# A third PSUM bank for the expert outputs, centering in the bank of the sums, and one pair sum moved from GpSimd to VectorE

**Trace summary.** The page is one execution under the profiler, slowest core; times in us unless marked ns, Lnnn a source line. Parts: engine busy times, 40 slices in busy tenths (PEclk is TensorE's granted clock), DMA queues, the critical chain, the costliest instruction groups (busy, mean ns, idle before and its releaser), DMA issues.

```text
span 990.7 us, 14612 instructions
## 1 busy us (share of the span) xinstructions
PE 910.3 (92%) x4644; PEld 318.9 (32%) x4644; DVE 646.5 (65%) x1237; ACT 552.3 (56%) x736; POOL 453.7 (46%) x411
## 2 busy tenths in 40 slices
PE   7678996879999899989999999998998899999997
PEld 3333332323333333323332333333332233333332
DVE  5458644856478665786559764686647966776565
ACT  4445663546645566556655566556664555555553
POOL 0432476226572286523783256632756229432322
PEclk9879997989999999999999999999999999999999
DMA  6048776298767777596786887667775967758640
GB/s 167 3 114 208 156 167 157 75 215 199 162 154 167 188 178 170 127 216 164 166 180 141 191 201 156 151 149 188 180 166 132 200 140 160 159 135 201 156 113 19
DMA packets 52929, 155.21 MB, mean 157 GB/s; under 512 B 25712, under 2 KB 41592, under 8 KB 45944
## 3 DMA queue, kind: packets, MB, share of 16 engines
q1 hardware_dynamic: 52856, 154.31, 67.9%
HBM read 138.78 MB, written 15.50 MB: 156 GB/s over the span
## 4 chain that ended last, share of the span: by engine, by line
PE 44%; POOL 19%; issue 17%; DVE 13%; DMA 4%; ACT 1%; POOLq 0%; SPq 0%; DVEq 0%; ACTq 0%
PE y L1142 18%; PE z L1000 18%; POOL r L525 5%; DVE wy L741 5%; POOL wy L557 5%; POOL xs L551 4%; POOL r L499 3%; DMA vt<-v_rows 3%; DVE x L822 3%; DMA wb<-w_rows 1%; DVE xs L883 1%; PE misc L1036 1%; PE z L1128 1%; PE misc L1039 1%; PE misc L1074 1%
## 5 line engine op out<-in xcount | busy, mean ns | idle before, releaser
L575 ACT ACTIVATE g<-z,b1t 128x896 f32<-128x896 f32 x448 | 432.7, 1004 | 322.2 <-PE z L1000 321.9
L741 DVE SCALAR_TENSOR_TENSOR wy<-y,b2t,wb 128x448 f32<-128x448 f32 x448 | 303.1, 679 | 287.3 <-PE y L1142 282.2
L1142 PE MATMUL y<-g,w 128*64 128x448 f32 x1792 | 396.8, 558 | 12.7 <-DVE wy L741 12.4
L1000 PE MATMUL z<-xs,w1c 64*128 64x448 f32 x1792 | 402.8, 568 | 2.5 <-ACT g L575 2.5
L557 POOL TENSOR_TENSOR wy<-wy 128x448 f32<-128x448 f32 x168 | 212.0, 1265 | 391.2 <-DVE wy L741 390.2
L1000 PEld LDWEIGHTS z<-xs,w1c 64*128 64x128 f32 x1792 | 155.5, 187 | 245.5 <-issue 181.9
L822 DVE TENSOR_TENSOR x<-x,wy 128x448 f32<-128x448 f32 x280 | 179.4, 641 | 18.1 <-POOL wy L557 17.9
L1142 PEld LDWEIGHTS y<-g,w 128*64 128x64 f32 x1792 | 110.5, 137 | 247.8 <-issue 159.9
L499 POOL TENSOR_TENSOR r<-vt,neg_half 128x14 f32<-128x14 f32 (+2 forms) x28 | 66.3, 2372 | 30.4 <-DMA vt<-v_rows 30.4
L525 POOL TENSOR_TENSOR r<-vt,neg_half 128x14 f32<-128x14 f32 (+2 forms) x28 | 71.0, 2536 | 1.1
L551 POOL TENSOR_TENSOR xs<-x,rb 128x448 f32<-128x448 f32 x49 | 55.6, 1144 | 5.1 <-DMA rb<-r_rows 5.1
(11 more groups left out here) (140 smaller groups left out, 382.5 us busy)
## 6 DMA issues: line engine op xcount, KB each, us to landing
wb<-w_rows SPq DMA_DIRECT2D x108, 896.0 KB, 10.4
x<-in_x_dram SPq DMA_DIRECT2D x56, 224.0 KB, 4.8
rb<-r_rows SPq DMA_DIRECT2D x28, 448.0 KB, 5.3
out_dram<-x SPq DMA_DIRECT2D x56, 224.0 KB, 7.9
rb<-r_rows SPq DMA_DIRECT2D x28, 336.0 KB, 5.2
wb<-w_rows SPq DMA_DIRECT2D x12, 224.0 KB, 4.3
v_rows<-vr SPq DMA_DIRECT2D x56, 7.0 KB
v_rows<-vr SPq DMA_DIRECT2D x56, 5.2 KB
```

The lines of the kernel that those rows point to most:

```text
L575: nc.scalar.activation(g[:, m % GBUF, :, :], z[:, m % 2, :, 0:N], ACT.Gelu, bias=b1t[:, e:e + 1]).then_inc(gelu_done, 1)
L741: nc.vector.scalar_tensor_tensor(out=wy[:, e, :], in0=y[:, e % 2, 0:N], scalar=b2t[:, e:e + 1], in1=wb[:, j % WBUF, e, :], op0=ALU.add, op ...
L1000: last = nc.tensor.matmul(z[:, s % 2, i, 0:N], w1c[part, e, :], xs[part, r % XBUF, k, :], start=True, stop=True)
L1142: last = nc.tensor.matmul(y[i * C:(i + 1) * C, s % 2, 0:N], w2[:, e, :], g[:, s % GBUF, i, :], start=True, stop=True)
```

**Starting point.**

| what | value |
|---|---|
| time, median of 3 runs (lowest to highest) | 997.92 us (991.99 to 998.75) |
| profiled execution: its time, its span | 992.83 us, 990.7 us |
| TensorE matmul (PE) busy | 910.3 us, 92% |
| VectorE (DVE) busy | 646.5 us, 65% |
| ScalarE (ACT) busy | 552.3 us, 56% |
| GpSimd (POOL) busy | 453.7 us, 46% |

**Reference program.**

```
x  = x + gate(ln_c(x))                   # gate: masked FFT -> sum over pixels -> 2 small layers -> sigmoid
t  = tokens of x                         # 16 x 3136 tokens of 64 channels
n  = ln_t(t)
probs = softmax(n @ gate_w + gate_b)     # 8 experts
cw = probs where it is one of the top 2, else 0
out = sum over e of cw[:, e] * (gelu(n @ W1[e] + b1[e]) @ W2[e] + b2[e])     # 64 -> 128 -> 64
t  = t + out
```

**Change tried.**

`y` gets three banks instead of two, and the instruction that writes `y` of slot s waits for the product of slot s - 3 instead of s - 2. The bank comes from `cen`; centering of rounds 2 and later now writes into `misc`, between its other users. GpSimd adds two pairs of a chunk's products (experts 0+1 and 2+3) instead of three, and VectorE joins six tiles per chunk instead of five. The table of slots is laid out anew: `LEAD` is 108 instead of 106, users of `misc` stand in different even slots, and second-half work of a round is moved.

```diff
-SUMMED = (1, 3, 5)
-JOINS = (1, 3, 6, 5, 7)
-JOIN_AT = (7, 9, 10, 11, 12)
+SUMMED = (1, 3)
+JOINS = (1, 4, 3, 5, 6, 7)
+JOIN_AT = (7, 8, 9, 10, 11, 12)
...
-LEAD = 106
+LEAD = 108
+YBUF = 3
...
-SECOND_LATER = 6
...
             at["load", r, k] = t0 + 2 * k
-            at["center1", r, k] = t0 + 13 + 2 * k
-            at["norm1", r, k] = t0 + 41 + 2 * k
-            at["add1", r, k] = t0 + 58 + 2 * k
-            at["square2", r, k] = t0 + (54 + k if k < 4 else 56 + k)
-            at["norm2", r, k] = t0 + 81 + k
-        for name, when in (("total", 54), ("hidden", 55), ("out", 56), ("gate", 57)):
+            at["center1", r, k] = t0 + (14 + 2 * k if k < 4 else 16 + 2 * k)
+            at["norm1", r, k] = t0 + 42 + 2 * k
+            at["add1", r, k] = t0 + 62 + 2 * k
+            at["square2", r, k] = t0 + (56 + k if k < 4 else 59 + k)
+            at["norm2", r, k] = t0 + 83 + k
+
+        for name, when in (("total", 55), ("hidden", 58), ("out", 60), ("gate", 61)):
             at[name, r, 0] = t0 + when
-        for name, when in (("var1", (20, 26)), ("vstore1", (21, 27)), ("vload1", (24, 29)), ("pow1a", (29, 31)),
-                           ("pow1b", (30, 32)), ("rstore1", (33, 35)), ("repeat1", (34, 36)),
-                           ("var2", (59, 63)), ("vstore2", (60, 64)), ("vload2", (63, 67)), ("combine", (70, 74)),
-                           ("pow2a", (71, 75)), ("pow2b", (72, 76)), ("rstore2", (74, 78)), ("repeat2", (75, 79)),
-                           ("logits", (85, 90)), ("turn_l", (86, 91)), ("weights", (95, 105)), ("turn_w", (97, 107)),
-                           ("wstore", (98, 108))):
+        for name, when in (("var1", (22, 30)), ("vstore1", (23, 31)), ("vload1", (26, 34)), ("pow1a", (31, 39)),
+                           ("pow1b", (32, 40)), ("rstore1", (35, 42)), ("repeat1", (36, 43)),
+                           ("var2", (62, 66)), ("vstore2", (63, 67)), ("vload2", (66, 70)), ("combine", (73, 77)),
+                           ("pow2a", (74, 78)), ("pow2b", (75, 79)), ("rstore2", (77, 81)), ("repeat2", (78, 82)),
+                           ("logits", (88, 94)), ("turn_l", (90, 96)), ("weights", (99, 111)), ("turn_w", (100, 112)),
+                           ("wstore", (101, 113))):
...
-            at[f"route{n}", r, 0] = t0 + 87 + n
-            at[f"route{n}", r, 1] = t0 + 96 + n
+            at[f"route{n}", r, 0] = t0 + 91 + n
+            at[f"route{n}", r, 1] = t0 + 103 + n
...
         if r == 1 and name not in ("repeat", "store", "norm1") and at[name, r, i] > BODY - LEAD + 40:
-            at[name, r, i] += SECOND_LATER
+            sooner = name in ("logits", "turn_l") or i == 0 and (name in ("weights", "turn_w", "wstore")
+                                                                 or name.startswith("route"))
+            at[name, r, i] += 4 if sooner else 8 if name in ("turn_w", "wstore") else 6
+    at["var2", 1, 1], at["vstore2", 1, 1] = 21, 22
...
-        y = ctx.enter_context(nc.psum_tensor("y", [128, 2, 512], fp32))
-        cen = ctx.enter_context(nc.psum_tensor("cen", [128, 512], fp32))
+        y = ctx.enter_context(nc.psum_tensor("y", [128, YBUF, 512], fp32))
...
-            return early_bank(k) if r == 0 else early_bank((6, 5, 4, 0, 1, 2, 3)[k]) if r == 1 else cen[:, 0:N]
+            return early_bank(k) if r == 0 else early_bank((6, 5, 4, 0, 1, 2, 3)[k]) if r == 1 else misc[:, 0:N]
...
             def misc_free(m):
                 for back in range(m - 1, FIRST - 1, -1):
+                    for r, k in due(back, "center1"):
+                        if r > 1:
+                            return pe.wait_ge(sq1_ready, nth(r, k))
...
                     if r > 1:
-                        cen_free(r, k)
+                        misc_free(m)
...
                         e = s % NE
-                        if s > 1:
-                            pe.wait_ge(wy_ready, s - 1)
-                        elif s == 0:
+                        if s == 0:
                             pe.wait_ge(xs_ready, CH)
                             pe.wait_ge(lg_ready, 2)
+                        elif s == 2:
+                            pe.wait_ge(w_spread, SPREAD)
+                        elif s >= YBUF:
+                            pe.wait_ge(wy_ready, s - YBUF + 1)
                         pe.wait_ge(gelu_done, s + 1)
                         for i in range(IMG):
-                            last = nc.tensor.matmul(y[i * C:(i + 1) * C, s % 2, 0:N], w2[:, e, :], g[:, s % GBUF, i, :],
+                            last = nc.tensor.matmul(y[i * C:(i + 1) * C, s % YBUF, 0:N], w2[:, e, :], g[:, s % GBUF, i, :],
```

More of the change, by code:

```diff
@@ L108, in schedule @@
                         ("spread2", (-82,)), ("norm2", (-81, -79, -79, -76, -74, -68, -68)),
-                        ("logits", (-80, -76, 6)), ("turn_l", (-78, 0, 7)),
-                        ("turn_ahead", (-73,)), ("weights", (-69, 3, 16)), ("turn_w", (1, 4, 18)),
-                        ("spread_w", (1, 1, 5, 5)), ("wstore", (1, 4, 18)), ("repeat", (2, 5, 6, 18, 20)),
[1 row of a table removed]
+                        ("logits", (-80, -76, 6)), ("turn_l", (-78, 0, 8)),
+                        ("turn_ahead", (-73,)), ("weights", (-69, 3, 16)), ("turn_w", (1, 4, 17)),
+                        ("spread_w", (1, 1, 5, 5)), ("wstore", (1, 4, 17)), ("repeat", (2, 5, 6, 18, 20)),
[1 row of a table added]
                         ("route3", (-74, 1, 11)), ("route4", (-73, 2, 12)), ("route5", (-72, 2, 13)),
@@ L314, in early_bank @@
         def early_bank(k):
-            return z[:, k // 2, k % 2, 0:N] if k < 4 else y[:, k - 4, 0:N] if k < 6 else cen[:, 0:N]
+            return z[:, k // 2, k % 2, 0:N] if k < 4 else y[:, k - 4, 0:N]
         def center1_bank(r, k):
-            return early_bank(k) if r == 0 else early_bank((6, 5, 4, 0, 1, 2, 3)[k]) if r == 1 else cen[:, 0:N]
+            return early_bank(k) if r == 0 else early_bank((6, 5, 4, 0, 1, 2, 3)[k]) if r == 1 else misc[:, 0:N]
         def square_of(k):
@@ L336, in spread_w_bank @@
         def spread_w_bank(e):
-            return cen if e % 2 else misc
+            return y[:, 2, :] if e % 2 else misc[:]
         block = ctx.enter_context(nc.Block())
@@ L581, in slot @@
                             act.wait_ge(rows2_psum, 3)
-                            nc.scalar.activation(u_row, cen[:, 0:HALF], ACT.Square).then_inc(mean_squared, 1)
+                            nc.scalar.activation(u_row, y[:, 2, 0:HALF], ACT.Square).then_inc(mean_squared, 1)
                         nc.scalar.activation(wy[:, k, :], xs[:, 0, k, :], ACT.Copy, scale=gate[:, 0:1]
@@ L740, in slot @@
                     dve.wait_ge(y_ready, s + 1)
-                    nc.vector.scalar_tensor_tensor(out=wy[:, e, :], in0=y[:, e % 2, 0:N], scalar=b2t[:, e:e + 1],
+                    nc.vector.scalar_tensor_tensor(out=wy[:, e, :], in0=y[:, s % YBUF, 0:N], scalar=b2t[:, e:e + 1],
                                                    in1=wb[:, j % WBUF, e, :], op0=ALU.add, op1=ALU.mult
@@ L945, in misc_free @@
                     for _, e in due(back, "spread_w"):
[L946 to L952, removed]
+                        return pe.wait_ge(w_spread, e + 1 if e % 2 == 0 else e)
             def rows_of(k, h):
@@ L1020, in slot @@
                     sum_rows(misc[:, HALF:2 * HALF], sel_c, square_of).then_inc(rows2_psum, 1)
-                    sum_rows(cen[:, 0:HALF], sel_d, lambda k: xs[:, 0, k, :]).then_inc(rows2_psum, 1)
+                    sum_rows(y[:, 2, 0:HALF], sel_d, lambda k: xs[:, 0, k, :]).then_inc(rows2_psum, 1)
                 for r, q in due(m, "var1"):
```

**Effect.** New time over old: 0.9622, so faster.

| | before | after |
|---|---|---|
| time, median of 4 runs each (lowest to highest) | 995.36 us (991.99 to 998.75) | 957.61 us (953.55 to 962.25) |
| profiled execution: its time, its span | 992.83 us, 990.7 us | 962.25 us, 960.3 us |
| PE busy | 910.3 us, 92% | 910.2 us, 95% |
| PE idle (span less busy) | 80.4 us | 50.1 us |
| DVE busy | 646.5 us | 678.5 us |

The ratio is 0.9622, 95% interval 0.9562 to 0.9682: the kernel became 38 us faster, where 21 us was forecast. The profiled execution after is the slowest of its four, so the two spans differ by only 30.4 us. The kernel after has a few more lines, so L1142 is now L1144, L557 is L560, L741 is L744 and L822 is L825.

The account below looks back on a forecast made before the run. TensorE was taken to bound the kernel, so only its idle time could be won back: gains of 10, 10, 4 and 6 us, 30 us in all, less 9 us of new waits, gave 21 us less, 977 us, between 964 and 994 us.

Parts of the forecast that it names:

- TensorE as the bound: Steady stretch of 112 us: TensorE bounds the kernel, busy for 106.78 us at a granted clock of 1.00.
- it can only win back TensorE's idle time: Whole kernel: no matmul is taken away, so only TensorE's idle time can shrink; its four largest waits sum to 44 us.
- The third bank: At y: it may lag its product by one more slot, so about 10 of 12.3 us of waits vanish.
- The gate's first layer: At the gate: standing three slots behind the total instead of one takes some 10 of 16.2 us.
- Transposes of the logits: At the logits' transpose: moving two slots behind the logits is worth about 4 of 4.5 us.
- the stall of the logits: Logits waiting for the second norm: perhaps 6 of 11.3 us come back, 7.8 us of it being one stall.
- the two reasons that were forecast for the stall: On GpSimd, before the second norm: two of four power operations and a third of the pair sums leave its way.
- New waits of 9 us: Centering on the shared bank and the sums behind the gate: new waits were let take back 9 us.
- Centering was to wait in the shared bank: Centering can wait on the shared bank; part of the 9 us allowed for new waits.
- The sums behind the gate: Behind the gate: sums have one slot instead of two; part of the 9 us allowed for new waits.
- The joins and pair sums: VectorE gets 56 more joins, 36 us, with room on average; GpSimd loses 56 sums, 71 us.
- The case in which a quarter of the shared bank's users wait a microsecond each: GpSimd, VectorE and shared bank chain: such waits eat over 30 us, giving 1003 us; slower by over 1% had 0.06.

**Why the prediction was right about the direction and wrong about the size.**

**Main cause.** It is the table of slots, with its lead of 108, and not the third bank or the moved sum. With the new table alone in the kernel before, the kernel took 957.57 us, as the whole change does (957.61 us). With the third bank and the centering in the shared bank alone it took 987.95 us, against 995.93 us. TensorE walks the slots in order, so a small matmul that stands one slot behind the VectorE or GpSimd step that feeds it holds back all `z` and `y` behind it. With the table alone TensorE's named waits (those that the profile puts down to an instruction, from 80 to 980 us), that of `y` left out, fell from 41.0 to 7.0 us.

Medians of a few runs do not resolve differences of a few us, since the opening of the kernel took anything from 52 to 58 us in the profiled executions. This table leaves the opening out (one profiled execution each; us):

| kernel | first expert matmul at | from there to the end |
|---|---|---|
| before | 53.4 | 937.3 |
| before, with the third bank and centering in the shared bank | 55.8 | 930.1 |
| before, with the new table | 51.9 | 903.3 |
| after | 57.3 | 903.0 |
| after, `y` over two banks | 51.9 | 899.9 |
| after, three pair sums | 51.8 | 901.0 |
| after, the gate's steps in consecutive slots | 58.0 | 907.6 |
| after, logits and routing at the old distances | 53.5 | 904.1 |
| after, the first norm's halves close together | 58.2 | 911.1 |

Behind the opening the change saved 34.3 us, the new table alone 34.0 us, the bank alone 7.1 us. That the medians before and after differ by 38 us, 3 to 4 us more, is within the spread of their runs (992 to 999 us before, 954 to 962 us after).

**TensorE as the bound: right, but "it can only win back TensorE's idle time" was wrong.** TensorE was busy for 106.78 of 112 us in a steady stretch before and for 111.44 us after. But busy time shrank as well, with the same matmuls: from the first expert matmul to the end it was 873.8 us before, 870.1 us after, 869.8 us with the table alone and 867.6 us with the bank alone.

**The third bank, forecast at 10 us: right in its own waits, wrong as a term of a sum.** The wait of `y` for the product fell by 9.0 us in the change and by 9.9 us with the bank alone. But with the bank alone other waits grew nearly as much: all named waits fell from 53.3 to 52.1 us only, and 6.2 of the 7.1 us that it saved behind the opening is busy time. With the new table in place and the bank's rotation put back to two, the time was 957.98 us: the wait came back with 14.6 us, and the wait of `z` for GELU, 8.3 us with three banks, went away. The two totals, 22.2 and 21.6 us, are nearly the same: it looks as if one slack were spent at two places.

**The gate's first layer, forecast at 10 of 16.2 us: too small, a step that failed.** All 16.2 us went. With the gate's four steps put back in consecutive slots in the new table, 8.7 us of that wait came back, and 4.6 us of time behind the opening (6 us by the medians).

**Transposes of the logits, 4 us, and the stall of the logits, 6 us: right in size** (4.5 us and 6.8 us gone). Of the two reasons that were forecast for the stall, only one is borne out. GpSimd's powers were a part of it: with the first norm's two halves close together again the logits waited 9.1 us once, against 4.5 us. The pair sums were not: with three of them put back the logits waited 4.6 us. The kernel with the close halves took 971.21 us, 13.6 us more by the medians but 8.1 us more behind the opening, and 7.0 us of wait is one that the experiment itself made; so the powers cost some 1 to 7 us there. Logits and routing alone at their old distances cost 2 us by the medians (959.58 us) and 1.1 us behind the opening.

**New waits of 9 us: too large, and the step that failed together with the gate.** Centering was to wait in the shared bank; it never did after the change (0.0 us), since the new table keeps the users of that bank at least two slots apart in all but the first rounds. It did with the table of before, 5.1 us for one reader. The sums behind the gate were to lose by standing one slot behind it; their wait fell from 5.9 to 2.4 us. What did grow was `z` for GELU by 5.8 us and the transposes of the weights by 3.1 us. So given back were 5.8 + 3.1 - 3.5 = 5.4 us, and gone were 16.2 + 9.0 + 6.8 + 4.5 = 36.5 us where 30 us was forecast: 31 us net in the named waits, not 21 us. Of the 10 us between them, 6.2 us is the gate and 3.6 us the new waits; the other terms nearly cancel.

**A term that the sum lacked: what a wait costs beside itself.** The named wait is not all. In the kernel before a pair of `y` without a wait, and one with a wait in its middle, look like this in the timeline of PE (start us, us):

```profile
417.42 1.72 PE L1142 MATMUL y<-g,w 128*64 128x448 f32 x8
419.08 1.77 PE L1000 MATMUL z<-xs,w1c 64*128 64x448 f32 x8
420.78 0.97 PE L1142 MATMUL y<-g,w 128*64 128x448 f32 x4
422.12 0.97 PE L1142 MATMUL y<-g,w 128*64 128x448 f32 x4 [0.37 <-DVE wy L741]
423.03 1.77 PE L1000 MATMUL z<-xs,w1c 64*128 64x448 f32 x8
```

From its start to the next `z` the first pair took 1.66 us and the second 2.25 us: 0.59 us more, of which only 0.37 us is called a wait and 0.22 us is booked as busy, since two halves of 0.97 us no longer overlap. Thirty such waits would come to 6.6 us more, an estimate from this one pair. With the bank alone, which left five of the thirty, busy time behind the opening fell by 6.2 us. The steady stretch from 237 to 797 us, where the granted clock was 1.00 in both, agrees: before, PE was busy for 528.93 us in 2625 matmuls, 0.2015 us each, and with the bank alone for 535.53 us in 2688, 0.1992 us each. After the change the 34.3 us behind the opening are 30.6 us less idle time and 3.7 us less busy time. That it is 3.7 and not 6 us is not explained; in the two stretches from 197 to 221 us the granted clock was 0.83 and 0.74, against 0.80 and 0.91 before, which may be a part of it.

**The joins and pair sums: right that VectorE had the room.** With three pair sums put back the kernel took 955.16 us, against 957.61 us with two, which is within the noise. The case in which a quarter of the shared bank's users wait a microsecond each, 1003 us, did not come: after the change all waits of that bank's users between 80 and 980 us sum to 10.6 us.

Not settled: the three parts of the table that were put back one at a time (the gate, logits with routing, the powers) cost 6, 2 and 6.6 us by the medians and 4.6, 1.1 and 1.1 us behind the opening, so some 7 to 15 of the 34 us. Which entries carry the rest, how much they stand in for each other, and what the longer lead does without the new positions, was not run.

**What to carry to other kernels.**

When engines walk a fixed table in order and one of them is the bound, look in its waits for small instructions that stand one slot behind their producer, and move the consumer at least two slots away before you spend a bank or move work between engines. Do not add up waits that may sit on the same slack: one more buffer may only move the wait to the next limit, as 14.6 us at `y` and 8.3 us at `z` did here. Count a wait in the middle of overlapped matmuls at more than its named length (0.59 us for 0.37 us here).

**What the hardware showed that was not expected.**

**The opening varies, and the clock with it.** In the profiled execution after the change the first expert matmul started at 57.31 us, before at 53.42 us, and in the kernel after with `y` over two banks at 51.90 us, though the work ahead of it is nearly the same. The centering matmuls of the first 60 us show it; this is their line in the kernel after, and then in the one with two banks in rotation (busy us, mean ns):

```profile
L1128 PE MATMUL z<-x,cmat 128*64 128x448 f32 x32 | 10.7, 838 | 0.4 <-DVE cmat L698 0.4
```

```profile
L1128 PE MATMUL z<-x,cmat 128*64 128x448 f32 x32 | 7.9, 645 | 0.4 <-DVE cmat L698 0.4
```

The granted clock over the first 125 us was 0.88 and 0.92. Over the nine kernels profiled here that start moved from 51.8 to 58.2 us, and in step with it the mean of these matmuls rose from 643 to 914 ns. Whether the slower clock makes the opening late or the other way round is not shown. Of the 7 us by which the spans differ less than the medians, the opening accounts for 3.9 us.

**The clock after a long wait.** Behind the one long wait of the logits the next `y` pair took 3.15 us before and 2.91 us after the change, where one at full clock takes 1.72 us. The lines of the kernel before:

```profile
158.70 1.72 PE L1074 MATMUL misc<-xs,gw 128*32 128x448 f32 x8 [7.79 <-POOL xs L551]
...
160.35 3.15 PE L1142 MATMUL y<-g,w 128*64 128x448 f32 x8
```

The granted clock was 0.67 in the mean from 149 to 161 us and 0.91 from 161 to 173 us, so in both stretches it was for a part at the lower of its two levels, 1.2 and 2.4 GHz. So some 1.4 us comes on top of the 7.8 us of that wait. The Trainium skill, "TensorE: Matmul & The Clock Gate", section "What's actually happening", says that TensorE has just these two clocks and drops to the lower one after idling; the trace agrees, with 1.72 us and 3.15 us for the same eight matmuls.

**Joins and pair sums took longer each.** A pair sum took 1265 ns in the mean before and 1401 ns after, a join 641 ns and 673 ns. It is not the number of joins: with the table alone, in the stretch from 237 to 797 us, they took 1367 and 698 ns, where the same groups took 1246 and 640 ns before. The products, which read `y` from PSUM, did not change: 679 ns and 678 ns. Perhaps, with less waiting at TensorE, the joins and the pair sums met more often. The Trainium skill, "SBUF — State Buffer", section "Who interferes with whom", says that a VectorE instruction with two inputs in SBUF and a GpSimd instruction that reads SBUF share a read port and that the later of the two waits; the longer means agree, but no run here took the two apart.
